# Differential attention feeding a mixture of experts: the heads' RMS norm on Pool per half group, and the seam to the feed forward in another order

## What was changed

The constant `neg_lam` is computed by Pool and no longer by DVE. The squares, the sums, the root and its inverse of the heads' norm, which ACT, DVE and Pool did once for each batch, go to Pool, which does them for each half group by a pow and a Newton step (`heads_norm`); the product with the weight stays one operation for each batch (`heads`). Pool does `shift_parts` ahead of `output`. The first sigmoid is an exponential on ACT followed by an addition and a reciprocal on DVE. The side work of the first chunk moves by up to one quad. At the seam, `up(0)` stands ahead of the last weighted values and `silu(0)` ahead of the last evacuation, DVE's wait for the last output is gone, and none of the first six `low` is on Pool. The buffers XH and XL lie behind the whole of the attention's buffers.

```diff
@@ SIDE, and who does low @@
-    NQ - 28: [("rms_squares", 0), ("rms_sums", 0)], NQ - 26: [("rms_root", 0)], NQ - 25: [("rms_scale", 0)],
-    NQ - 11: [("heads_T", 0)], NQ - 10: [("proj", 0), ("stats", ("f", 0))], NQ - 9: [("norm", ("f", 0))],
-    NQ - 8: [("x_T", ("f", 0))], NQ - 7: [("affinity", 0)], NQ - 6: [("top", 0)], NQ - 5: [("sum", 0)], NQ - 3: [("gate_T", 0)],
+    NQ - 12: [("heads_T", 0)], NQ - 11: [("proj", 0), ("stats", ("f", 0))], NQ - 10: [("norm", ("f", 0))],
+    NQ - 8: [("x_T", ("f", 0))], NQ - 7: [("affinity", 0)], NQ - 6: [("top", 0)], NQ - 5: [("sum", 0)], NQ - 4: [("gate_T", 0)],
...
-    (0, 14): [("gate_T", 1), ("rms_squares", 1), ("rms_sums", 1)], (0, 15): [("rms_root", 1), ("rms_scale", 1)],
+    (0, 14): [("gate_T", 1), ("heads", 1)],
...
+POOL_BUSY = 6
...
-    return works((n, w), DVE_SIDE) and not works((n, w), POOL_SIDE) or not works((n, w), POOL_SIDE) and w % 3 == 0
+    return g >= POOL_BUSY and (works((n, w), DVE_SIDE) and not works((n, w), POOL_SIDE) or not works((n, w), POOL_SIDE) and w % 3 == 0)
...
@@ buffers @@
-        gap = (front - (used[ctx] - kept)) // 4
+        gap = (used[attn] - (used[ctx] - kept)) // 4
...
@@ Pool @@
+            pool.wait_ge(lam_exp, 1)
+            link(nc.gpsimd.tensor_tensor(neg_lam[:], lam_e[:, 1:2], lam_e[:, 0:1], op=ALU.subtract))
+            link(nc.gpsimd.tensor_scalar(neg_lam[:], neg_lam[:], -LAMBDA_INIT, None, ALU.add))
...
-            for hs in range(1, 2 * NG - 2):
+            def heads_norm(k):
+
+                o = O[:, k // 2, 4 * (k % 2):4 * (k % 2) + 4, :].rearrange("p t (h v) -> p (t h) v", v=VD)
+                pool.wait_ge(o_done, k + 1)
+                link(nc.gpsimd.tensor_tensor(rms_q[:], o, o, op=ALU.mult))
+                link(nc.gpsimd.tensor_tensor(rms_q[:, :, 0:4], rms_q[:, :, 0:4], rms_q[:, :, 4:8], op=ALU.add))
+                link(nc.gpsimd.tensor_tensor(rms_q[:, :, 0:2], rms_q[:, :, 0:2], rms_q[:, :, 2:4], op=ALU.add))
+                link(nc.gpsimd.tensor_tensor(rms_v[:], rms_q[:, :, 0], rms_q[:, :, 1], op=ALU.add))
+                link(nc.gpsimd.tensor_scalar(rms_v[:], rms_v[:], 1.0 / VD, EPS_A, ALU.mult, ALU.add))
+                link(nc.gpsimd.tensor_tensor(rms_r[:], rms_v[:], POWER[:].to_broadcast([P, 8]), op=ALU.pow))
+                link(nc.gpsimd.tensor_tensor(rms_t[:], rms_r[:], rms_r[:], op=ALU.mult))
+                link(nc.gpsimd.tensor_tensor(rms_t[:], rms_t[:], rms_v[:], op=ALU.mult))
+                link(nc.gpsimd.tensor_scalar(rms_t[:], rms_t[:], -0.5, 1.5, ALU.mult, ALU.add))
+                link(nc.gpsimd.tensor_tensor(rms_r[:], rms_r[:], rms_t[:], op=ALU.mult))
+                link(nc.gpsimd.tensor_tensor(o, o, rms_r[:].unsqueeze(2).to_broadcast([P, 8, VD]), op=ALU.mult))
...
+            for hs in range(1, 2 * NG):
+                shift_parts(hs)
                 if hs >= 2:
                     output(hs - 2)
-                shift_parts(hs)
-                if hs % 2 == 0:
+                if hs % 2 == 0 and hs < 2 * NG - 2:
                     pool.wait_ge(av_done, TB * hs)
                     values((hs // 2 + 1) % 2, hs // 2 + 1)
+                if 2 <= hs < 2 * NG - 1:
+                    heads_norm(hs - 2)
+                if hs == 2 * NG - 3:
+                    heads(0)
...
             for where in range(NQ - BODY + HEAD_Q, NQ):
-                if where in (NQ - 22, NQ - 14):
-                    hs = 2 * NG - 2 + (where == NQ - 14)
-                    output(hs - 2)
-                    shift_parts(hs)
                 side(where)
-                if where == NQ - 4:
-                    output(2 * NG - 2)
-            output(2 * NG - 1)
+                if where == NQ - 11:
+                    heads_norm(2 * NG - 3)
+            for k in (2 * NG - 2, 2 * NG - 1):
+                output(k)
+                heads_norm(k)
...
@@ ACT @@
-                        nc.scalar.activation(EX, AFF, ACT.Sigmoid).then_inc(ex_ok, 1)
+                        if isinstance(where, int):
+                            nc.scalar.activation(EX, AFF, ACT.Exp, scale=-1.0).then_inc(ex_ok, 1)
+                        else:
+                            nc.scalar.activation(EX, AFF, ACT.Sigmoid).then_inc(ex_ok, 1)
...
-            evac_out(NQ + 1)
-            copy_out(2 * NG - 1)
...
+            silu(0)
+            evac_out(NQ + 1)
+            silu(1)
+            copy_out(2 * NG - 1)
...
@@ DVE @@
-                if s == 0:
-                    dve.wait_ge(lam_exp, 1)
-                    link(nc.vector.tensor_tensor(neg_lam[:], lam_e[:, 1:2], lam_e[:, 0:1], op=ALU.subtract))
-                    nc.vector.tensor_scalar(neg_lam[:], neg_lam[:], -LAMBDA_INIT, None, ALU.add).then_inc(lam_ok, 1)
...
+                        if isinstance(where, int):
+                            dve.wait_ge(ex_ok, arg + 1)
+                            link(nc.vector.tensor_scalar(EX, EX, 1.0, None, ALU.add))
+                            link(nc.vector.reciprocal(EX, EX))
...
-            dve.wait_ge(o_done, 2 * NG)
...
@@ PE @@
-            for s in range(-LEAD, NQ):
-                quad(s)
-            for h in range(2):
-                weighted_values(NQ - 1, h)
...
+            for s in range(-LEAD, NQ):
+                quad(s)
             pe.wait_ge(w_lo, 4)
             pe.wait_ge(xl_ok, 1)
-            pe.wait_ge(m_free, len(ITEM))
+            pe.wait_ge(*evacuated(("gate_T", 0)))
             up(0)
+            for h in range(2):
+                weighted_values(NQ - 1, h)
+            up(1)
             out_tile(2 * NG - 1)
-            pe.wait_ge(p_ready, len(TILE))
             for g in range(2 * NCH * WIDES):
                 n, w = divmod(g, WIDES)
+                if g == 1:
+                    pe.wait_ge(p_ready, len(TILE))
                 side((n, w))
...
-                if g:
+                if g > 1:
                     up(g)
```

More of the change, by code:

```diff
@@ L212, in is_full @@
     return g % WIDES < FULL
-DVE_SIDE = ("proj", "stats", "norm", "y_T", "out_b", "top", "sum", "rms_sums")
-POOL_SIDE = ("stats", "x_T", "affinity", "top", "sum", "rms_scale")
+DVE_SIDE = ("proj", "stats", "norm", "y_T", "out_b", "top", "sum")
+POOL_SIDE = ("stats", "x_T", "affinity", "top", "sum", "heads")
+POOL_BUSY = 6
 def works(where, stages):
@@ L308, in hybrid_layer @@
         ident = sb("ident", [P, P]); identb = sb("identb", [P, P], BF16)
-        WQKV = sb("WQKV", [P, 3, DIM]); WPRJ = sb("WPRJ", [P, DIM]); CENT = sb("CENT", [E, DIM])
         WT = sb("WT", [P, 4, DIM])
@@ L320, in hybrid_layer @@
         ln_inv = sb("ln_inv", [P, 2, 4]); ln_tmp = sb("ln_tmp", [P, 2, 4])
-        rms_r = sb("rms_r", [P, TB * GPB * 2])
+        rms_q = sb("rms_q", [P, 8, VD]); rms_v = sb("rms_v", [P, 8]); rms_r = sb("rms_r", [P, 8]); rms_t = sb("rms_t", [P, 8])
         POWER = sb("POWER", [P, 1]); MINUS = sb("MINUS", [P, 1])
@@ L336, in hybrid_layer @@
         R1 = SQ[:, 0:2 * BANK // DIM, :].rearrange("p t c -> p (t c)").rearrange("p (j n) -> p j n", j=2)
+        WQKV = sb("WQKV", [P, 3, DIM], where=prep); WPRJ = sb("WPRJ", [P, DIM], where=prep); CENT = sb("CENT", [E, DIM], where=prep)
         ZEROS = sb("ZEROS", [P, SEQ], BF16, where=prep); ONES = sb("ONES", [P, SEQ], BF16, where=prep)
@@ L351, in hybrid_layer @@
         ZERO = sb("ZERO", [P, SHIFTS], where=attn)
-        front = used[attn]
         QA = sb("QA", [P, 2, R // 2, SEQ], BF16, where=attn)
@@ L377, in hybrid_layer @@
         assert used[ctx] <= 207 * 1024, used[ctx]
-        HSQ, CH = SQ[:, 0:TB, :], SQ[:, TB:TB + 4, 0:E]
+        CH = SQ[:, TB:TB + 4, 0:E]
         AFF, BI, EX, BR = (SQ[:, j:j + 2, :].rearrange("p t c -> p (t c)").rearrange("p (t e) -> p t e", e=E)
                            for j in (TB + 4, TB + 6, 0, 2))
-        rms_s, rms_sd, rms_t = (SQ[:, TB + 4 + j, :] for j in range(3))
         PS = ctx.enter_context(nc.psum_tensor("PS", [P, 8, BANK], F32))
@@ L410, in hybrid_layer @@
         av_done, o_evac, o_done, v_cp = (sem(n) for n in ("av_done", "o_evac", "o_done", "v_cp"))
-        lam_ok, o_step = sem("lam_ok"), sem("o_step")
+        o_step = sem("o_step")
         sh_split, sh_w, sh_r = sem("sh_split"), sem("sh_w"), sem("sh_r")
-        rms_sq, rms_var, rms_sd_ok, rms_r_ok, rms_step, heads_ok = (
-            sem(n) for n in ("rms_sq", "rms_var", "rms_sd_ok", "rms_r_ok", "rms_step", "heads_ok"))
+        heads_ok = sem("heads_ok")
         side_full, side_act, side_dve = sem("side_full"), sem("side_act"), sem("side_dve")
@@ L671, in output @@
                 pool.wait_ge(p_ready, TILE["out", k] + 1)
-                if k == 0:
-                    pool.wait_ge(lam_ok, 1)
                 sums, each = OSB[:, k % 2, :, VD], ORC[:].rearrange("p (m s) -> p m s", s=2)
@@ new lines, in heads @@
+            def heads(b):
+                pool.wait_ge(v_cp, NG)
+                nc.gpsimd.tensor_tensor(
+                    XC[:, b * TB:(b + 1) * TB, :].rearrange("p t (g v) -> p t g v", v=2 * VD),
```

(24 more changed lines are left out.)

## What the kernel has to compute

```python
def attention_a(x, ...):                      # x: (2, 1024, 128), 16 heads, HD = 4
    lam = exp(sum(lq1 * lk1)) - exp(sum(lq2 * lk2)) + LAMBDA_INIT
    a1 = sdpa(q[:, :, :, 0], k[:, :, :, 0])   # softmax over 1024 keys, v has 8 columns
    a2 = sdpa(q[:, :, :, 1], k[:, :, :, 1])
    o = a1 - lam * a2
    o = o * rsqrt(mean(square(o)) + 1e-5) * sub_norm_w * (1 - LAMBDA_INIT)   # over 8 values
    return o.reshape(B, N, C) @ w_proj.T + b_proj

def ffn(x, ...):                              # 64 experts, each 128 -> 64 -> 128, top 8
    aff = x @ centroids.T
    idx = top_k(aff + expert_biases, 8)
    w = sigmoid(aff[idx]); w = w / (sum(w) + 1e-8)
    return silu(x @ Ws_up) @ Ws_down + sum_e w_e * (silu(x @ W_up[e]) @ W_down[e])

x = x + attention_a(layernorm(x)); x = x + ffn(layernorm(x))
x = x + attention_b(layernorm(x)); x = x + ffn(layernorm(x))
```

## Where the time went without the edit

| | |
|---|---|
| median of 3 runs | 1163.82 us (1159.25 to 1165.16) |
| profiled execution, its span | 1170.74 us, 1168.9 us |
| mean granted clock of PE | 0.904 |
| busy: PE, DVE, ACT, Pool | 1058.2, 967.8, 910.5, 399.9 us |
| 512 reductions to a maximum (DVE) | 586.0 us |
| 1024 exponentials (ACT) | 544.1 us |
| 32 pow of 128x16 (Pool, in `output`) | 93.7 us, 2929 ns each |
| 2 squares of 128x1024 (ACT) | 2.1 us |
| 2 table loads for the root, 2 for the exponential, 8 for the sigmoid (ACT) | 2.6, 2.6, 10.3 us |

### One profiled run, no edit

How to read it: one execution, slowest core, us unless ns; L and a number is a source line. 1 busy time by engine, 2 the same in 40 slices (tenths; PEclk the granted TensorE clock), 3 DMA queues, 4 the chain that set the end, 5 groups by cost and what they waited for, 6 DMA issues and landing times.

```text
span 1168.9 us, 21285 instructions
## 1 busy us (share of the span) xinstructions
PE 1058.2 (91%) x8016; PEld 530.6 (45%) x8016; DVE 967.8 (83%) x1169; ACT 910.5 (78%) x1485; POOL 399.9 (34%) x563
## 2 busy tenths in 40 slices
PE   6379999999999999999998998999889998999998
PEld 3012222222222222222222235767677776777876
DVE  7799999999999999999998724788866987688665
ACT  5169999999999999898998875866756775677665
POOL 3352323223232323232314332364423532352333
PEclk9569999999999999999997867998989898989999
DMA  8901110111011101110010005655557565756773
GB/s 276 290 3 47 48 47 9 41 48 48 12 38 49 47 20 30 49 47 24 27 49 20 3 1 126 171 145 140 135 144 193 132 154 137 190 140 165 187 194 100
DMA packets 80470, 108.89 MB, mean 93 GB/s; under 512 B 23536, under 2 KB 33520, under 8 KB 80368
## 3 DMA queue, kind: packets, MB, share of 16 engines
q1 hardware_dynamic: 70752, 103.07, 33.2%
q10 hardware_dynamic: 9616, 4.46, 1.5%
HBM read 95.57 MB, written 11.93 MB: 92 GB/s over the span
## 4 chain that ended last, share of the span: by engine, by line
PE 41%; DVE 32%; ACT 14%; DMA 5%; issue 4%; POOL 2%; SPq 1%; ACTq 0%; DVEq 0%; POOLq 0%
DVE NEGMAX L1046 22%; PE PS L1300 12%; ACT PR L843 9%; PE PS L1273 6%; PE PS L1403 5%; PE PS L1405 5%; PE PS L1404 5%; DMA GATE<-gate_d 3%; DVE HF L1070 3%; DVE XC L992 2%; PE PS L1246 2%; PE PS L1282 2%; DVE HL L1078 2%; ACT HH L935 1%; ACT PS L942 1%
## 5 line engine op out<-in xcount | busy, mean ns | idle before, releaser
L1046 DVE TENSOR_REDUCE NEGMAX<-PS 128x1 f32<-128x1024 f32 x512 | 586.0, 1216 | 38.3 <-PE PS L1246 37.0
L843 ACT ACTIVATE PR<-PS 128x512 f32<-128x512 f32 x1024 | 544.1, 599 | 73.4 <-PE PS L1273 62.6
L1300 PE MATMUL PS<-PR,VG 128*32 128x256 f32 (+1 forms) x3840 | 337.5, 425 | 9.8 <-ACT PR L843 0.6
L1273 PE MATMUL PS<-QB,KB 32*128 32x512 bf16 x1024 | 286.8, 397 | 2.8 <-ACT PR L843 2.0
L1070 DVE TENSOR_TENSOR HF<-PS,GATE 128x1024 f32<-128x1024 f32 x128 | 156.0, 1222 | 105.0 <-ACT PS L942 72.0
L1246 PE MATMUL PS<-KA,QA 32*128 32x512 bf16 x1024 | 194.7, 401 | 48.6 <-DVE NEGMAX L1046 39.8
L942 ACT ACTIVATE PS<-PS 128x1024 f32<-128x1024 f32 x128 | 129.2, 1010 | 95.4 <-PE PS L1405 94.2
L676 POOL TENSOR_TENSOR ORC<-OSB,MINUS 128x16 f32<-128x16 f32 x32 | 93.7, 2929 | 274.9 <-ACT OSB L863 260.5
L1273 PEld LDWEIGHTS PS<-QB,KB 32*128 32x128 bf16 x1024 | 80.6, 92 | 227.0 <-ACT PR L843 155.7
L753 POOL TENSOR_TENSOR HL<-HF,HH 128x1024 fp32r<-128x1024 f32 (+1 forms) x46 | 104.8, 2280 | 178.5 <-ACT HH L935 178.2
L935 ACT ACTIVATE HH<-HF 128x1024 fp32r<-128x1024 f32 (+1 forms) x136 | 139.7, 1028 | 25.8 <-DVE HF L1070 24.8
(11 more groups left out here) (178 smaller groups left out, 855.9 us busy)
## 6 DMA issues: line engine op xcount, KB each, us to landing
GATE<-gate_d SPq DMA_DIRECT2D x256, 256.0 KB, 4.1
QA<-q_stack SPq DMA_DIRECT2D x64, 128.0 KB, 2.6
QB<-q_stack SPq DMA_DIRECT2D x16, 256.0 KB, 2.9
KB<-k_stack SPq DMA_DIRECT2D x16, 256.0 KB, 2.9
KA<-k_stack SPq DMA_DIRECT2D x60, 64.0 KB, 2.4
q_stack<-PARTS SPq DMA_DIRECT2D x12, 256.0 KB, 4.5
k_stack<-PARTS SPq DMA_DIRECT2D x12, 256.0 KB, 4.4
RAWU<-in_L_ffn_W_up_dram ACTq DMA_DIRECT2D x4, 512.0 KB, 11.1
```

The source lines that it names most:

```text
L843: nc.scalar.activation(PR[:, s % PRING, r, :], PS[:, SCORE_BANK[n], :], ACT.Exp, scale=SCALE_A).then_inc(p_ready, 1)
L1046: nc.vector.tensor_reduce(NEGMAX[:, hs % 2, col:col + 1], PS[:, e:e + 2, :].rearrange("p b n -> p (b n)"), axis=AX_X, op=ALU.max, negate=T ...
L1273: mm(PS[:, SCORE_BANK[n], :], KB[strip, u, mt * P:(mt + 1) * P], QB[strip, u, half * BANK:(half + 1) * BANK], start=True, stop=True).then_ ...
L1300: last = mm(PS[STRIP * r:STRIP * (r + 1), 7, cols], VG[:, u, mt, r // 2, :], PR[:, s % PRING, r, cols], start=mt == 0, stop=mt == TB - 1 a ...
```

## A guess before measuring

DVE's maxima were taken to pace attention at 19.2 us per half group, ACT nearly as full, with PE fullest in the feed forward. Savings of 5.2 + 7 + 6.5 + 3 + 1.5 = 23.2 us gave 1141 us, range 1131 to 1154.

## On the chip

Faster: a run takes 2.5% less time than it did.

The kernel after took 1134.42 us (median of 4 runs, 1133.01 to 1139.30) against 1164.49 us (median of 4, 1159.25 to 1166.16): ratio 0.9754, 95% interval 0.9717 to 0.9791, so 2.5% faster. The terms behind it were off in both directions, as the traces show.

What follows compares the result with a forecast made beforehand.

Steps and rivals of the forecast that it cites:

- neg_lam, 5.2 us: Ahead of the steady attention: neg_lam on DVE ended only with Pool's 8.81 us subtraction; moved to Pool, 5.2 us saved.
- The batch norm in the attention, 7 us: Attention, first batch: two half groups took 45.5 us, needing 38.4; squares, sums, root, table loads and lower-clock matmuls go, 7 saved.
- The seam, 6.5 us: Attention to feed forward: first gated product no longer waits for the last output's pow, first sigmoid-linear unit sooner; 6.5 us saved.
- the new order drops that wait: Seam: the first gated product's wait, until 716.77, for the last output's pow, started at 711.61, goes; part of 6.5 us.
- fits in 19.2: Attention: Pool's extra work of about 5 us per half group, one pow and ten small operations, fits in its 19.2 us.
- The second batch's norm, 3 us: Feed forward: second batch's square, root and two table loads leave a stage only partly bound by ACT; 3 us saved.
- The first sigmoid without its loads and the earlier proj give perhaps 1.5, since PE runs at the lower clock there: Last quads of the attention: no table loads for the first sigmoid and an earlier projection save perhaps 1.5 us.
- The way to end slower: Attention: DVE's shift copy waits for Pool's pow, 0.8 us per half group, 24 us back, 1170 us; slower by over 0.5%: 0.03.

## Review

### Why the prediction was right about the time, and wrong in two of its terms

The kernel is faster because it no longer stands still at five places where one slow step held up the others. The largest part, 9.0 us, is gone from the last quads of the attention: there short waits of PE were followed by quads at half its clock, and with three things put back together (on Pool the output ahead of the split of the maxima, the side work at its old quads, the sigmoid with its table loads) these quads took 57.4 us instead of 47.5.

Measured on a second trace of the kernel before, which ran the steady attention at the same clock as the one of after, the span falls by 28.5 us: 9.0 in the attention's last quads, 6.2 at neg_lam, 5.8 at the first batch's norm, 4.7 at the seam, 2.6 in the feed forward (the second batch's norm), 0.2 elsewhere. The forecast was 1.5, 5.2, 7, 6.5 and 3, in that order, 23.2 in all. The largest single cause is the one that had the smallest term.

**neg_lam, 5.2 us: right.** The forecast was that the operation lasts only because it ends with a long one on Pool, and that all of its time comes back. A subtraction of one element on DVE took 5.25 us in the first trace of before, 6.62 in the second and 2.53 with it put back on DVE, and ended each time within 0.1 us of the end of Pool's subtraction of 128x4096. The Trainium skill, page "SBUF — State Buffer", section "SBUF: two separate sides", says that DVE and Pool share one pair of ports as an exclusive lock, which a DVE operation with two SBUF inputs needs. By that rule, the three traces agree. On Pool the operation took 0.19 us. The steady attention began 5.5, 6.2 and 3.0 us later in these three traces than in the one of after, counted from the same run of reductions: about the whole stall comes back.

**The batch norm in the attention, 7 us: right in kind, a little large.** The forecast was that squares, sums, root and table loads cost two half groups 7 us, and that Pool can do them within the time of a half group. The two half groups took 44.0 us and now take 38.3; with the norm put back on ACT and DVE, 43.9. With the norm on Pool a steady half group took 19.14 us, as before. The 7 us were read from an execution whose granted clock was 0.95, not 1.00, in this part.

**The seam, 6.5 us: the step "the new order drops that wait" was right, the net was not.** With the old order put back the seam was 7.0 us longer. But the forecast charged Pool's new work with nothing ("fits in 19.2"), and at the seam it isn't hidden: the last heads_norm delays the root of the second chunk's norm, and with the norm off Pool the seam was 1.9 us shorter. What was left was 4.7, and 7.0 less 1.9 is 5.1: nothing is left at the seam for the two parts that no run put back, none of the first six `low` on Pool and the place of XH and XL.

**The second batch's norm, 3 us: right.** The forecast took its square, root and loads out of a stage that ACT binds only in part. It was 2.6 us between the two kernels; with the norm put back alone, 3.5.

**"The first sigmoid without its loads and the earlier proj give perhaps 1.5, since PE runs at the lower clock there": the step that failed.** The last quads took 56.5 us and take 47.5. The lower clock was taken as given, as a limit that would stay; it was a consequence. In the kernel before PE waited 1.20 us for the parts of the last shifts, behind Pool's output, 1.14 us for the chunk's norm and 2.44 us for ACT between two table loads, and the granted clock fell to 0.50 (1.2 GHz) after the first and after the last. At that clock PE needs 3.1 us for a quad where ACT needs 2.2, so a wait of 1 or 2 us can cost several quads 0.9 us each. With the output ahead of the split of the maxima, the side work's quads and the sigmoid put back together, the last quads took 57.4 us, all of the 9 and a little more, and PE was busy without a gap at 0.50 for 25 us of them: by 3.1 us for a quad that is an estimate of at most 8 quads, and 7 us lost on them. With the side work's quads and the sigmoid alone they took 51.5. Singly, in one trace each, the order with the quads gave 48.9 and the sigmoid 49.5, inside the scatter of the same code (47.5 to 49.7). So together they cost more than the sum of each alone. How long the clock stays down changed even after the same wait: after 1.72 us for the gates it was 0.69 for one stretch of 5 us in the kernel after, and 0.62, 0.50 and 0.52 for three with only neg_lam put back. How much of the 9 us is due to each part isn't settled. The Trainium skill, page "TensorE: Matmul & The Clock Gate", Part 1, "What's actually happening", has these two levels, the lower one after PE has been idle. The 0.50 here is that lower level, and it came after the waits of 1.20 and 2.44 us, but not after the one of 1.14. The 0.95 of the first trace of before is neither level.

One cost behind that term was named rightly, the table loads of the first sigmoid. The Trainium skill, page "ScalarE: Activation LUTs", section "What ACT_TABLE_LOAD costs", gives 1283 ns for the load, and with the draining 2.66 us for a switch. The traces agree with the first (1.28 us), not with the second: in the second trace of before, from the first load to the next exponential, with two loads and the sigmoid, 3.0 us passed.

**The way to end slower fell.** It was that DVE's copy of the shifts would wait for the pow that now runs beside it. In the kernel after (timelines of Pool and of DVE):

```profile
228.96 2.91 POOL L672 TENSOR_TENSOR ORC<-OSB,MINUS 128x16 f32<-128x16 f32 x1
```

```profile
230.94 0.21 DVE L1055 COPY SHT<-PS 48x128 bf16<-48x128 bf16 x1
```

The copy reads PSUM, stands in the middle of the pow, and takes 0.21 us as before; none of the 32 copies took more than 0.22. The new order wasn't a risk but a need: with the norm on Pool and output ahead of the split of the maxima, 29 half groups took 564.0 us, not 555.1 (and 564.8 against 555.3 in the two kernels that also had the old side work and the sigmoid). The forecast had no such cost of the old order.

**The sum.** The last quads gave 7.5 us more than forecast and neg_lam 1.0 more; three terms that were too large hid 3.4 us of that, and so 28.5 came of 23.2. That the misses had different signs was luck. Between the medians of the timed runs the gain is 30.1 us.

### What to carry to other kernels

A stretch of PE at half clock in a profile is a symptom: look for the 1 or 2 us of waiting that stand just ahead of it, and price them with the quads that may follow at that clock, 0.9 us each here, not with themselves alone. Work moved to an idle engine is free only where that engine has no deadline: ask what it does next, and for whom, at each place, above all at seams, and put the step with a deadline first. And take a second trace of the kernel before ahead of splitting a gain into stages: the first one here was 8 us longer than the second, of the same program.

### What the runs showed of the hardware that wasn't expected

One execution of the kernel before had a granted clock of 0.95 through 520 us of steady work, where the next one of the same program had 1.00; in stretches of 5 us, too, it read 0.95. It moved a half group from 19.14 to 19.24 us and no more, since DVE and not PE sets the pace there.

The mean clock differs between executions of one program, and the time with it: with the old order on Pool and the old quads of the side work put back, two of four executions took 1146 to 1147 us at a mean clock of 0.973 and 0.974, the other two 1155 to 1157 at 0.960 and 0.961. Where the clock was lower in these two isn't shown.

At the lower clock PE can be busy without a gap and stay there: in the kernel with the old order on Pool, the old quads of the side work and the sigmoid put back together, 25 us of full PE from 675 to 700 us had a granted clock of 0.50.
